# Packed constants, and key projections of three chunks ahead of the value projections, at the start of an eight-core transformer layer

## The diff under test

The nine constants become two arrays: the four rotary tables as one of 512 KB, and identity, Hadamard matrix, key decay, state decay and RMS weights as one of 88 KB, each with its own semaphore. GpSimd waits for both before it issues the first weight piece. In group 0, TensorE projects K of chunks 0, 1, 2, then V of chunks 0, 1, 2, with the transposes of chunks 2 and 3 and the first two state products among them; from chunk 3 on, the order is as it was. The other engines follow that order. The banks and counts of the evacuations (`ahead`, `by_scalar`) are renumbered to fit.

```diff
 def ahead(g, p, kind):
+    if g == 0 and p < 3:
+        return p + 3 * kind
     return 40 * g + 2 * p + kind
...
+    small = place("small_s", 176, F32, 208896)
+    idents, H128s = small[:, 0:64].bitcast(BF16), small[:, 64:128].bitcast(BF16)
...
     # gpsimd_program
+        e.wait_ge(s("small_landed"), 16)
+        e.wait_ge(s("tables_landed"), 16)
         for c in range(4):
             load_piece(wk_h, 0, c, WK[0], "wk_landed")
         for c in range(4):
             load_piece(wv_h, 0, c, WV[0], "wv_landed")
-        e.wait_ge(s("consts_landed"), 16 * 9)
...
-                if p:
+                if p == 2 and g == 0:
+                    carry(0, 0)
+                    carry(0, 1)
+                elif p and (g or p > 2):
                     carry(g, p - 1)
...
     # tensor_program
-        e.wait_ge(s("consts_landed"), 16 * 9)
+        e.wait_ge(s("small_landed"), 16)
         turn_normed("ln1", 0, xn[0])
+        turn_normed("ln1", 1, xn[1])
+        e.wait_ge(s("wk_landed"), 64)
+        for p in range(3):
+            e.wait_ge(s("ln1_placed"), 2 * (p + 1))
+            project(ahead(0, p, 0), lambda k: xlna[:, of_chunk(k, p)], WK[0])
+            if p == 0:
+                turn_normed("ln1", 2, xn[0])
+        e.wait_ge(s("wv_landed"), 64)
+        for p in range(3):
+            project(ahead(0, p, 1), lambda k: xlna[:, of_chunk(k, p)], WV[0])
+            if p == 0:
+                turn_normed("ln1", 3, xn[1])
+            else:
+                add_to_state(0, p - 1)
         for g in range(4):
-            for p in range(8):
+            for p in range(0 if g else 3, 8):
...
     # scalar_program
-        for dst, src in ((idents, id_h), (cosp, cosp_h), (sinp, sinp_h), (kds, kd_h), (r128s, r128_h),
-                         (cosm, cosm_h), (sinm, sinm_h), (rmsc, rmsc_h), (H128s, H128_h)):
-            e.dma_start(out=dst[:, :], in_=src.ap()).then_inc(s("consts_landed"), 16)
+        e.dma_start(out=small[:, :], in_=small_h.ap()).then_inc(s("small_landed"), 16)
+        e.dma_start(out=tables[:, :], in_=tables_h.ap()).then_inc(s("tables_landed"), 16)
...
+        place_normed("ln1", 1, xlna, 1)
+        root("ln1", 2)
+        pass_part(ahead(0, 0, 0), ktok[0])
+        place_normed("ln1", 2, xlna, 2)
+        pass_part(ahead(0, 1, 0), ktok[1])
+        root("ln1", 3)
+        place_normed("ln1", 3, xlna, 3)
+        e.wait_ge(s("state_mm"), 1)
+        pass_part(ahead(0, 2, 0), ktok[0])
+        root("ln1", 4)
...
     # vector_program
-        measure_x(0)
-        measure_x(1)
-        norm_x(0)
-        norm_x(1)
-        e.wait_ge(s("consts_landed"), 16 * 9)
+        for n in range(3):
+            measure_x(n)
+            norm_x(n)
+        e.wait_ge(s("small_landed"), 16)
+        e.wait_ge(s("tables_landed"), 16)
+        rotary_products(turn_ahead(0, 0), ahead(0, 0, 0), cosp, sinp, 0)
+        rotary_products(turn_ahead(0, 1), ahead(0, 1, 0), cosp, sinp, 1)
+        measure_x(3)
+        norm_x(3)
+        rotary_products(turn_ahead(0, 2), ahead(0, 2, 0), cosp, sinp, 2)
+        decay_v_ahead(0, 0)
+        decay_v_ahead(0, 1)
+        update_state(0, 0)
+        measure_x(4)
+        norm_x(4)
+        decay_v_ahead(0, 2)
+        update_state(0, 1)
```

More of the change, by code:

```diff
@@ L44, in rotary_tables, with host_constants @@
     return np.cos(theta).astype(np.float32), np.sin(theta).astype(np.float32)
-def host_constants(core_id):
+def host_constants(core_id, rms_cols):
     import ml_dtypes
@@ L65, in host_constants @@
     H128 = np.where(_popcount_parity(i[:, None] & i[None, :]) == 0, 1.0, -1.0)
+    identity = np.eye(128).astype(ml_dtypes.bfloat16).view(np.float32)
+    hadamard = H128.astype(ml_dtypes.bfloat16).view(np.float32)
     return {
-        "cosm": cosm, "sinm": sinm, "cosp": cosp, "sinp": sinp,
+        "tables": np.ascontiguousarray(np.concatenate([cosm, sinm, cosp, sinp], axis=1)),
         "dmask": dmask.astype(np.float32), "qdec": qdec.astype(np.float32),
-        "kd": kd.astype(np.float32), "r128": r128.astype(np.float32),
-        "H128": H128.astype(ml_dtypes.bfloat16), "identity": np.eye(128).astype(ml_dtypes.bfloat16),
+        "small": np.ascontiguousarray(np.concatenate(
+            [identity, hadamard, kd.astype(np.float32), r128.astype(np.float32), rms_cols], axis=1)),
     }
@@ L198, in evacuation_counts @@
             by_vector += [1, 1]
-            by_scalar += [1, 0]
+            by_scalar += [1, 0] if g or p > 2 else [1, 1] if p == 0 else [1, 0] if p == 1 else [0, 0]
         for m in range(8):
@@ L233, in build_program @@
     w2_h = nc.dram_tensor("w2_t", [4, 32, 128, 1024], F32, kind="ExternalInput")
[L234 to L238, removed]
+    tables_h = nc.dram_tensor("tables", [128, 1024], F32, kind="ExternalInput")
+    small_h = nc.dram_tensor("small", [128, 176], F32, kind="ExternalInput")
     dm_h = nc.dram_tensor("dmask", [4, 128, 512], F32, kind="ExternalInput")
     qd_h = nc.dram_tensor("qdec", [4, 128, 512], F32, kind="ExternalInput")
[L241 to L244, removed]
     out_h = nc.dram_tensor("out", [T, D], F32, kind="ExternalOutput")
@@ L271, in build_program @@
     xn = [place(f"xn{i}", D, BF16, 57344 + 4096 * i) for i in range(2)]
-    cosm, sinm, cosp, sinp = [place(n, 256, F32, 163840 + 1024 * i) for i, n in enumerate(("cosm_s", "sinm_s", "cosp_s", "sinp_s"))]
+    tables = place("tables_s", 1024, F32, 163840)
+    cosm, sinm, cosp, sinp = [tables[:, 256 * i:256 * (i + 1)] for i in range(4)]
     ktok = [place(f"ktok{i}", 512, BF16, 184320 + 1024 * i) for i in range(2)]
@@ L286, in build_program @@
     qds = place("qds", 512, F32, 205824)
[L287 to L291, removed]
+    small = place("small_s", 176, F32, 208896)
+    idents, H128s = small[:, 0:64].bitcast(BF16), small[:, 64:128].bitcast(BF16)
+    kds, r128s, rmsc = small[:, 128:144], small[:, 144:160], small[:, 160:176]
     eps_sb = place("eps_sb", 1, F32, 209600)
@@ L1153, in host_prep @@
              "wq_t": wq_t, "wk_t": wk_t, "wv_t": wv_t, "wo_t": wo_t,
-             "w1_t": w1_t, "w3_t": w3_t, "w2_t": w2_t, "rms_cols": rms_cols}
-        m.update(host_constants(core))
+             "w1_t": w1_t, "w3_t": w3_t, "w2_t": w2_t}
+        m.update(host_constants(core, rms_cols))
         in_maps.append(m)
```

## The computation

```python
x = x + attn(layernorm(x))        # x is (4, 2048, 2048) f32
x = x + ffn(layernorm(x))

def attn(x):                      # 16 heads of 128, chunks of 128 tokens
    q, k = rotary(x @ Wq), rotary(x @ Wk)
    v = x @ Wv
    # per chunk, kv is the running state of a head:
    #   inter  = (q * q_decay) @ kv
    #   intra  = ((q @ k.T) * dmask) @ v
    #   kv     = r**128 * kv + (k * k_decay).T @ v
    return rms_norm(inter + intra) @ Wo

def ffn(x):
    hidden = silu(x @ W1.T) * (x @ W3.T)
    return fwht(hidden) @ W2.T    # fwht: Walsh-Hadamard over 8192
```

## Where the time went without the edit

| | |
|---|---|
| time, median of 3 runs (lowest to highest) | 2174.97 us (2174.65 to 2176.09) |
| profiled execution, its own time | 2176.15 us |
| its span on the slowest core (core 3) | 2174.6 us |
| spans of the 8 cores | 2169.5 to 2174.6 us |
| TensorE busy | 2105.1 us, 97% of the span |
| VectorE, ScalarE, GpSimd busy | 38%, 13%, 12% |
| chain that ended last | TensorE 93%, DMA 3%, VectorE 2% |
| granted TensorE clock, mean of each core | 0.998 to 0.999 |
| WK of group 0 | 4 pieces issued 1.6 to 3.3 us, landed 14.4 to 24.3 us after issue |
| DMA share 0 to 12, 12 to 24, 24 to 36, 36 to 46, 46 to 60 us | 0.82, 1.04, 1.03, 0.73, 0.10 |

### Profiler output for the unedited kernel

How to read it: one execution, slowest core, us unless ns; L and a number is a source line. 1 busy time by engine, 2 the same in 40 slices (tenths; PEclk the granted TensorE clock), 3 DMA queues, 4 the chain that set the end, 5 groups by cost and what they waited for, 6 DMA issues and landing times.

```text
span 2174.6 us, 28732 instructions; the slowest of 8 cores (2169.5 to 2174.6 us)
## 1 busy us (share of the span) xinstructions
PE 2105.1 (97%) x10736; PEld 992.8 (46%) x10736; DVE 817.6 (38%) x1305; ACT 288.0 (13%) x434; POOL 261.4 (12%) x476
## 2 busy tenths in 40 slices
PE   1999999999999999999999999999999989999999
PEld 0555445455455444444444444444444434444444
DVE  1665334334245431121322134422322592343442
ACT  0333112022022121111111111111111000000000
POOL 0222232322331000000000000000000000000000
PEclk9999999999999999999999999999999999999999
DMA  7751430521445435444444444444444564666672
GB/s 166 184 139 37 77 50 1 88 40 30 78 72 143 142 101 114 71 77 72 75 78 70 76 76 71 77 74 72 78 71 75 173 193 114 199 176 208 170 211 78
DMA packets 62486, 222.68 MB, mean 102 GB/s; under 512 B 7568, under 2 KB 8080, under 8 KB 58256
## 3 DMA queue, kind: packets, MB, share of 16 engines
q0 software_dynamic: 27648, 100.68, 28.2%
q1 hardware_dynamic: 24192, 102.77, 15.4%
q10 hardware_dynamic: 10512, 17.40, 3.0%
HBM read 304.70 MB, written 16.78 MB: 148 GB/s over the span
## 4 chain that ended last, share of the span: by engine, by line
PE 93%; DMA 3%; DVE 2%; issue 1%; ACT 1%; ACTq 0%; DVEq 0%; SPq 0%
PE pP L518 29%; PE pl L709 20%; PE pg L700 20%; PE p L716 19%; DMA H128s<-H 2%; PE pX L527 1%; DMA w2land<-w_t 1%; PE pg L687 1%; PE pg L688 1%; PE pA L585 1%; DVE mom L886 0%; DMA xland<-x 0%; PE pg L664 0%; PE pl L670 0%; PE pO L561 0%
## 5 line engine op out<-in xcount | busy, mean ns | idle before, releaser
L700 PE MATMUL pg<-xln,wb 128*128 128x512 bf16 x2016 | 445.4, 379 | 0.0
L709 PE MATMUL pl<-xln,wb 128*128 128x512 bf16 x2016 | 445.4, 379 | 0.0
L716 PE MATMUL p<-wb,hid 128*128 128x512 bf16 x1856 | 406.1, 381 | 9.5 <-DVE xln L1086 5.4
L1097 DVE TENSOR_TENSOR htmp<-gsil,pl 128x1024 bf16<-128x1024 bf16 x64 | 78.2, 1221 | 655.7 <-PE pl L709 643.7
L700 PEld LDWEIGHTS pg<-xln,wb 128*128 128x128 bf16 x2016 | 197.3, 98 | 237.9
L709 PEld LDWEIGHTS pl<-xln,wb 128*128 128x128 bf16 x2016 | 197.3, 98 | 237.9
L716 PEld LDWEIGHTS p<-wb,hid 128*128 128x128 bf16 x1856 | 181.7, 98 | 232.8 <-issue 17.5
L863 ACT ACTIVATE gsil<-pg 128x1024 bf16<-128x1024 f32 x64 | 65.6, 1024 | 771.4 <-PE pg L700 771.4
L1085 DVE TENSOR_TENSOR wb<-w2land 128x512 bf16<-128x512 f32 x128 | 88.4, 690 | 179.5 <-PE p L716 162.4
L1067 DVE TENSOR_TENSOR hid<-hid 128x1024 bf16<-128x1024 bf16 x160 | 110.3, 689 | 9.7 <-ACT hid L855 0.2
L1068 DVE TENSOR_TENSOR hid<-hid 128x1024 bf16<-128x1024 bf16 x160 | 109.6, 685 | 0.0
(11 more groups left out here) (108 smaller groups left out, 1792.9 us busy)
## 6 DMA issues: line engine op xcount, KB each, us to landing
wb<-w_t POOLq DMA_DIRECT2D x128, 512.0 KB, 5.2
w2land<-w_t SPq DMA_DIRECT2D x128, 512.0 KB, 4.5
xland<-xa SPq DMA_DIRECT2D x8, 1024.0 KB, 7.1
xland<-x SPq DMA_DIRECT2D x8, 1024.0 KB, 5.6
xs<-x SPq DMA_DIRECT2D x8, 1024.0 KB, 8.2
xp_s<-xs SPq DMA_DIRECT2D x8, 1024.0 KB, 5.4
xlna<-wo_t POOLq DMA_DIRECT2D x8, 512.0 KB, 7.2
xln<-xp_s ACTq DMA_DIRECT2D x16, 256.0 KB, 17.1
```

The costliest lines, as they stand in the source:

```text
L700: mm = e.matmul(pg[par][:, HALF[half]], wb1[par][:, k * 128:(k + 1) * 128], xln[:, col(k, half)], start=(k == 0), stop=(k == 15))
L709: mm = e.matmul(pl[par][:, HALF[half]], wb3[par][:, k * 128:(k + 1) * 128], xln[:, col(k, half)], start=(k == 0), stop=(k == 15))
L716: return e.matmul(p8[tc][:, :], hid[:, hs:hs + 128], w2_tile(mblk, d, p), start=(at == 0), stop=(at == 63))
L1097: e.tensor_mul(htmp[par][:, :], gsil[par][:, :], pl[par][:, :]).then_inc(s("gated"), 1)
```

## Timing with the edit

Change in run time: -0.4%.

The changed kernel takes 2166.58 us (median of 5 runs, the fastest 2165.36) against 2175.47 us before (5 runs): 8.9 us less, and a ratio of 0.996, 95% interval 0.9944 to 0.9976.

A forecast was written before the change was run, and what follows sets the result against it. TensorE's start and standing were taken to set the end. WV near 49 plus 16.5 us puts the end of K of chunk 3 at 65.5 instead of 79.71: about 14 us gained, 2161 us, between 2155 and 2169.

The forecast's parts named there:

- the full 40 us: At TensorE's start: taking constants off the wait does not free 40 us, because WV landed no earlier, at 45.6 us.
- the end of K of chunk 3: On TensorE: from this point, 79.71 us before, both orders have the same work left; its shift is the gain.
- the landing of the weights: On the DMA engines: WK estimated to land near 31 us and WV near 49.
- The 16.5 us: TensorE behind WV: V, V, V, K at 3.5 each, 2 us of transposes and state products, a short bank wait.
- 18 us between the two landings: On the DMA engines: WK estimated near 31 us, WV near 49, with transfers filling the engines.
- the 25.6 put down for both blocks: DMA time for both weight blocks, 4.2 MB at 6.1 us a MB.
- the issue at 11 us: Before the first weights: the change holds them back until about 11 us and leaves a gap of 2 to 3.
- Chunk 4 of x: DMA load let in earlier by the change; x takes 3.3 us a MB, chunks 0 to 4 together 17 us.
- The rival with the tables landing after 20 us: Large table late, weights start after 20 us, WV lands near 65, time 2180 us; slower was given 0.04.

## Review

### Why the prediction held, and by how much it was off

The main cause lies in how the first chunks (128 tokens each) are started. Before, TensorE did nothing until the ninth constant landed at 45.5 us, though WK, the weights of K, had landed at 27.6 us on the same core. With the constants packed into two arrays and nothing else changed, K of chunk 0 starts at 26.6 us and the kernel took 2167.1 us against 2176.3 before, the ratio of the whole change (0.996): the earlier constants make the gain. With the new order of K and V and nothing else it took 2175.4 (ratio 0.9998). The new order pays only on top of the packing: it lets K of three chunks run while WV, the weights of V, is on its way. With packing and no gate, that is, with the weights issued at once and not only when the constants are there, it brought another 4.6 us (2167.1 to 2162.5); the intervals of these two ratios overlap, and the start of the first projection to Q, at 118.8 and 114.2 us on the latest core, carries the verdict. The gate, which is part of the change, takes most of this back.

That taking the constants off the wait would not free the full 40 us was right. With packing alone, K of chunk 0 started at 26.6 us, and V of chunk 0 then stood 12.1 us for WV.

That the end of K of chunk 3 is the place to measure was nearly right. The prediction took the rest as unchanged from there. It ended 9.1 us earlier on the core that was slowest before, and the first Q started 8.3 us earlier; between the two stands a new wait of 1.2 us of TensorE for VectorE, ahead of K of chunk 4. From the first Q to the end all eight kernels of this study take 2048.3 to 2049.6 us, so the whole outcome is made in the first 126 us.

The size was off: 14 us were forecast, 9 measured; the time of 2166.6 us lies inside the stated range, 2155 to 2169. The step that was off is the landing of the weights, of WK first. The forecast had WK near 31 us, K of three chunks from 31 to 46, then a wait until WV near 49. On core 3 WK landed at 41.5 us. K of the three chunks then ran from 41.73 to 54.60 without a stop, and WV, at 54.1, was there when they ended; on no core did TensorE stand more than 0.7 us ahead of V of chunk 0. With WK at 41.5, WV at 49 would have gained nothing: in the changed kernel TensorE waits for WK, and WV keeps pace with its work. V of chunk 0 started at 54.4 us instead of 49, and this is what the gain lacks. The 16.5 us from there to the end of K of chunk 3 were right (70.6 less 54.4 is 16.2).

That WV was missed by only 5 us and WK by 10 is luck. The forecast left 18 us between the two landings, some 5 more than WV's own 12.8 (half of the 25.6 put down for both blocks), for x beside it. But chunk 4 of x, issued at 29.7 us, landed at 41.1, ahead of WK's last piece, and WV landed 12.6 us behind WK, about what was put down for it alone.

Most of WK's delay is the gate: with the weights issued at once, WK landed at 33.5 us on the same core (31.6 to 33.5 on all eight, against 36.5 to 41.5). The forecast put the issue at 11 us with a gap of 2 to 3 behind it. The tables landed at 14.4, the first piece was issued at 15.0, and from 14 to 18 us the DMA engines had a share of 0.09, against 1.04 with the weights issued at once. The rest was not split: three chunks of x, issued at 15.2, 20.1 and 29.7 us, landed before WK, and how much each of them costs it was not measured.

What the gate costs is shown twice. With the new order the kernel took 2162.5 us without it and 2166.5 with it, and WV landed at 49.4 and 54.1 us on the latest core; with the old order 2167.1 and 2171.8 us, and 46.0 and 51.6. In both pairs the intervals of the ratios overlap, and the landings carry the verdict: 4 to 5 us of the time. It bought little, since the tables landed at 17.9 us on core 3 without it and at 14.4 with it, before WK in both.

Chunk 4 of x, which the new order lets in before WV has landed, was counted, at 3.3 us. Measured, with its load held until WV had landed and no gate, the eight landings of WV moved from a median of 48.2 to 44.7 us, which is near that, and the kernel took 2159.4 us against 2162.5. With the gate kept, the hold moved WV's median landing by 2.6 us; the time of its one execution, 2165.5 us, cannot be told from the changed kernel's. Gate and early chunk together thus give back some 7 us of what packing and order can bring: 2159.4 against 2166.5.

The rival with the tables landing after 20 us, behind two chunks of x, did not come about: they landed at 14.4.

Why packing helps is shown only as a whole. On core 3, beside the same weights and in the same order, the last of the nine landed at 45.5 us, and the same 0.6 MB in two transfers was there at 16.9, in 288 packets on that queue instead of 1,296. The page "DMA: Bandwidth & Descriptors" of the Trainium skill, section "Queues, rings and completion order", says that each DMA engine takes turns between the queues that have work, packet by packet.
A rival to the packing stands untested. Before, the five constants that the first chunks use (identity, two rotary tables of the other half, key decay, state decay) had landed by 26.9 us on core 3. The four that came at 33.1 to 45.5 us, the two rotary tables of the core's own half, the RMS weights and the Hadamard matrix, are used only later; all nine share one semaphore. A semaphore for the first five alone might have let K of chunk 0 start near WK's landing at 27.6 us with nothing packed.

### What to carry to other kernels

Where a start waits for constants, look first which of them it needs and when each lands, and pack them; holding other transfers back for them is a separate step that costs its own idle time on the DMA engines, so time it by itself. When a wait is taken away, look for the transfer that lands next, and size the gain by that landing in its new schedule: what is issued later, what now shares the engines with it. Then ask of each further transfer whether the work in front of it already covers its landing: here the work behind WK covered WV. An earlier norm, an earlier free buffer or any other step that lets a later load in sooner can delay the load that is needed first.

### What the runs showed of the hardware

The same 0.6 MB of constants on ScalarE's queue, beside the same weights, was complete at 45.5 us as nine transfers and at 16.9 as two. In the five kernels that issued the weights at 1.6 us, the eight cores saw WV land within 1.7 to 2.3 us of each other; in the three that issued them behind the constants, at 13.5 to 15.1 us, the landings spread over 3.7 to 4.6 us. In the kernel without the gate, sixteen matmuls of 128x512 that followed 2.9 us of standing on core 3 took 5.30 us, with a granted clock of 0.50 from 52 to 54 us, against 3.62 for those that follow at once. In the changed kernel the first sixteen, after 19.6 us of standing, took 5.07 us though the profile shows a granted clock of 1.00 there; this was not explained.
